# Moving the cast of the queries' high half from GpSimd to VectorE, and the output bias to the end of GpSimd's batch

**Profiler page.** How to read it: one execution, slowest core, us unless ns; L and a number is a source line. 1 busy time by engine, 2 the same in 40 slices (tenths; PEclk the granted TensorE clock), 3 DMA queues, 4 the chain that set the end, 5 groups by cost and what they waited for, 6 DMA issues and landing times. The chain is left out here.

```text
span 1034.6 us, 17575 instructions
## 1 busy us (share of the span) xinstructions
PE 921.1 (89%) x5148; PEld 658.5 (64%) x5148; DVE 743.4 (72%) x1707; ACT 593.3 (57%) x1627; POOL 410.4 (40%) x293
## 2 busy tenths in 40 slices
PE   4677999999999999999999995762799999999998
PEld 2345665665665665665665563431699898998987
DVE  6756777777777777777777664526878878788784
ACT  2327877877977977977977976735323223232231
POOL 3963854854754764764674671000000000000000
PEclk9898999999999999999999998876799999999999
DMA  9175446546536536536536525573011111111111
GB/s 274 46 176 129 121 125 140 138 116 151 133 110 162 127 104 168 129 96 174 121 109 165 123 77 135 175 238 131 21 63 48 53 61 61 61 42 59 61 41 41
DMA packets 54589, 116.55 MB, mean 113 GB/s; under 512 B 11992, under 2 KB 20568, under 8 KB 54296
## 3 DMA queue, kind: packets, MB, share of 16 engines
q1 hardware_dynamic: 53416, 115.29, 40.3%
q10 hardware_dynamic: 816, 0.79, 0.3%
q0 software_dynamic: 320, 0.02, 0.2%
HBM read 47.24 MB, written 17.30 MB: 62 GB/s over the span
## 5 line engine op out<-in xcount | busy, mean ns | idle before, releaser
L512 POOL TENSOR_TENSOR vs<-vs,neg_half 128x16 f32<-128x16 f32 x66 | 198.7, 3027 | 191.0 <-DVE vs L1015 190.6
L887 ACT ACTIVATE sc<-sc,nm 128x240 f32<-128x240 f32 x512 | 226.7, 463 | 24.8 <-DVE ed L1057 24.8
L1052 DVE TENSOR_REDUCE pm<-sc 128x64 f32<-128x1024 f32 x128 | 156.6, 1223 | 62.2 <-PE sc L717 60.4
L896 ACT ACTIVATE pt<-sc 128x1024 f32<-128x1024 f32 x128 | 124.2, 1024 | 42.6 <-PE sc L738 42.6
L1531 ACT ACTIVATE hb<-hb 128x352 f32<-128x352 f32 x64 | 31.9, 498 | 187.1 <-DVE hb L1587 187.1
L717 PE MATMUL sc<-KS,QS 96*128 96x256 f32 x512 | 103.0, 324 | 29.8 <-ACT sc L887 28.2
L668 PE MATMUL ring<-wq,xT 128*128 128x512 f32 x256 | 118.8, 607 | 9.2 <-ACT xT L864 4.2
L717 PEld LDWEIGHTS sc<-KS,QS 96*128 96x128 f32 x512 | 73.0, 194 | 81.1 <-ACT sc L887 61.9
L770 PE MATMUL ring<-wo,ot 128*128 128x512 f32 x256 | 122.2, 602 | 0.7 <-DVE ot L1108 0.7
L887 ACT ACTIVATION_READ_ACCUMULATOR sc<-sc,nm 128x1 f32 x512 | 121.0, 236 | 0.0
L738 PE MATMUL sc<-QS,KS 100*128 100x256 f32 x512 | 82.2, 303 | 12.6 <-DMA QS<-s_lo 11.5
(11 more groups left out here) (154 smaller groups left out, 1850.3 us busy)
## 6 DMA issues: line engine op xcount, KB each, us to landing
QS<-q_hi SPq DMA_DIRECT2D x128, 128.0 KB, 2.3
KS<-k_hi SPq DMA_DIRECT2D x128, 128.0 KB, 2.3
xin<-in_x_dram SPq DMA_DIRECT2D x16, 512.0 KB, 3.4
QS<-q_lo SPq DMA_DIRECT2D x64, 128.0 KB, 2.3
KS<-k_lo SPq DMA_DIRECT2D x64, 128.0 KB, 2.3
xres<-in_x_dram SPq DMA_DIRECT2D x16, 512.0 KB, 3.3
x_scratch<-xres SPq DMA_DIRECT2D x16, 512.0 KB, 3.9
x<-x_scratch SPq DMA_DIRECT2D x16, 512.0 KB, 3.2
```

What stands on the lines that cost most here:

```text
L512: pool.tensor_tensor(w, w, neg_half[0:rows, :], ALU.pow).then_inc(rstd, 1)
L887: last = act.activation(s, s, ACT.Exp, bias=nm[:, t, h:h + 1], accum_out=den[:, t, h:h + 1])
L896: act.activation(pt[g % 2][:, (p % 2) * 2:(p % 2) * 2 + 2, :], sc[p % 2][:, :, :], ACT.Exp).then_inc(sc_evac[p % 2], 1)
L1052: dve.tensor_reduce(pieces, s.rearrange("p h (c n) -> p h c n", n=DCA), AX_X, ALU.max, negate=True).then_inc(g_max, 1)
```

**Starting point.**

| | before |
|---|---|
| time, median of 3 executions | 1037.52 us (1036.41 to 1038.14) |
| the profiled execution: time / span | 1036.41 us / 1034.6 us |
| TensorE busy | 921.1 us (89%) |
| VectorE busy | 743.4 us (72%) |
| ScalarE busy | 593.3 us (57%) |
| GpSimd busy | 410.4 us (40%) |
| granted TensorE clock, mean | 0.960 |

**Task.**

```python
q = _ln((x @ Wq + bq).reshape(b, s1, H, HD), qn_w, qn_b)       # 16 heads of 32
k = _ln(kv[..., :HD], kn_w, kn_b); v = kv[..., HD:]            # from y_main @ Wk, y_main @ Wv
ctx     = softmax(q k^T * SCALE) v                             # 240 keys
ctx_dca = softmax(q k_dca^T * SCALE) v_dca                     # 16 keys
x = x + (ctx + ctx_dca) @ Wo + bo
x = x + ffn(_layernorm(x))                                     # top 2 of 6 experts, gelu
```

**Patch.** The cast `q_hi <- qf` goes from GpSimd, where it was the last operation of a batch (or the first of `p2`), to VectorE, where it follows `group_max(b, 1)` (or opens `p2`). VectorE gets the waits that go with it at the end of its step, and GpSimd loses them. The output bias of batch b goes from GpSimd's next step, behind `q_low` and `dca_keys`, to the end of its step of batch b, ahead of them.

```diff
--- before.py
+++ after.py
@@ -516,16 +516,6 @@
             wait(pool, k_lo_rdy, m)
             pool.tensor_copy(kf[:, :, KEYS:TOK], kdT[:, :, bass.ts(m, DCA)]).then_inc(kd_rdy, 1)
 
-        def q_made(step, m):
-
-            for name in ("QT0", "QT1"):
-                wait_evac(pool, step, name, m - 2)
-            wait(pool, q_in, STACKED * m)
-
-        def q_high(m):
-
-            pool.tensor_copy(q_hi[:, :, :], qf[:, :, :]).then_inc(q_hi_rdy, 1)
-
         def q_low(m):
 
             pool.wait_ge(q_hi_rdy, m + 1)
@@ -546,14 +536,6 @@
                 pool.tensor_tensor(values, values, w.unsqueeze(2).broadcast_to(values.shape),
                                    ALU.mult).then_inc(k_norm, 1)
 
-        def output_bias(m):
-
-            pool.wait_ge(r_ld, 16 * (m + 1))
-            pool.wait_ge(wo_ld, 32)
-            pool.tensor_tensor(xres[:, :, :], xres[:, :, :],
-                               bo_b[:, :].unsqueeze(1).broadcast_to([P, T, D]),
-                               ALU.add).then_inc(res_rdy, 1)
-
         def row_root(m):
 
             pool.wait_ge(ln_ag, T * (m + 1))
@@ -566,17 +548,11 @@
                 row_root(0)
                 small_loads()
             if step in KEYED:
-                if step == "p2":
-                    q_made("p1", 0)
-                    q_high(0)
                 q_low(b + 1)
                 if step == "p2":
                     for j in range(2):
                         wait_evac(pool, "p2", f"KD{j}", -1)
                 dca_keys(b + 1)
-            if step in WOUT:
-                output_bias(b - 1)
-            if step in KEYED:
                 k_low(b + 1)
             if step in PROJ:
                 for k in range(T):
@@ -590,12 +566,15 @@
             if step == "p1":
                 for c in range(ND):
                     root(4 + c, 4 + c, P)
-            if step in PROJ and step != "p1":
-                q_made(step, b + 2)
             if step in STATS and step != "p0":
                 row_root(b + 4)
-            if step in PROJ and step != "p1":
-                q_high(b + 2)
+            if step in ATTN:
+
+                pool.wait_ge(r_ld, 16 * (b + 1))
+                pool.wait_ge(wo_ld, 32)
+                pool.tensor_tensor(xres[:, :, :], xres[:, :, :],
+                                   bo_b[:, :].unsqueeze(1).broadcast_to([P, T, D]),
+                                   ALU.add).then_inc(res_rdy, 1)
 
         walk(pool, body)
 
@@ -1094,6 +1073,11 @@
             bank = wait_full(dve, step, f"K{c}", b)
             dve.tensor_tensor(by_head(kb[0:ROWS[c], c, :]), by_head(bank[0:ROWS[c], :]),
                               kv_half(bkv_b[0:ROWS[c], :], 0), ALU.add).then_inc(taken(step, f"K{c}"), 1)
+
+        def q_high(m):
+
+            wait(dve, q_in, STACKED * m)
+            dve.tensor_copy(q_hi[:, :, :], qf[:, :, :]).then_inc(q_hi_rdy, 1)
 
         def k_high(step, b):
 
@@ -1162,7 +1146,10 @@
                     dca_bias(dk[:, c * D:(c + 1) * D], f"DK{c}", 0)
                     sum_squares(4 + c, 4 + c, dca_values(c))
                 row_stats(2)
+                for name in ("QT0", "QT1"):
+                    wait_evac(dve, step, name, b)
             if step == "p2":
+                q_high(0)
                 for c in range(ND):
                     dca_bias(vdca[:, c, :], f"DV{c}", 1)
                 for c in range(ND):
@@ -1199,6 +1188,8 @@
                     residual(step, b, t)
                 return
             group_max(b, 1)
+            if keyed:
+                q_high(b + 1)
             for k in (2, 3, 4):
                 group_max(b, k)
             if keyed:
@@ -1248,6 +1239,9 @@
             ctx_out(step, b, 3)
             wait_evac(dve, step, "PV3", b)
             carry_wait(dve, scratch).then_inc(ctx_rdy, 1)
+            if proj:
+                for name in ("QT0", "QT1"):
+                    wait_evac(dve, step, name, b)
 
         walk(dve, body)
```

**Forecast.** TensorE was taken to set the pace in steady attention, with no change there; the opening's 2.9 us and the clock's 0.3 us gave 1037.5 - 3.2 = 1034.3 us, between 1031.0 and 1037.6 us.

**Effect.** Change in run time: +0.96%.

The changed kernel took 1047.65 us (median of 6 executions, 1044.93 to 1048.72), beside 1037.68 us for the kernel before on the same chip: a ratio of 1.0096, 95% interval 1.0082 to 1.0110. It is about 10 us slower, where 3.2 us less had been forecast. The two profiled executions lie further apart, 12.3 us by their spans (1034.6 and 1046.9 us), as that of the kernel before was its fastest.

A forecast was written before the change was run, and what follows sets the result against it.

The forecast's parts named there:

- The price of the cast on VectorE: Steady attention batches: the cast moved to VectorE costs 0.69 us, as the like cast of the keys does.
- The rival: Steady batches: GpSimd's two-input operations hold the cast, or waits delay maxima; 4.5 us over 15 batches, 1038.8 us; slower: 0.11.
- The cast fills a wait of 0.65 us ahead of the third maximum: Steady batches, VectorE's wait for TensorE: the cast fills it, shifting the chain about 0.1 us inside 0.3 us of slack.
- GpSimd gains nothing in the steady batches: Steady batches: one 1.03 us cast less gains nothing; the bias delays the low half 1.3 us, behind 5.04 us of issues.
- The opening, a gain of 2.9 us: Before the first maximum: earlier query transfers bring the load of x forward, until query normalisation bounds at about 71.0 us.
- A softer fall of the clock: Opening: a shorter TensorE gap may soften the clock's fall, put at another 0.3 us.

**Why the prediction was wrong.**

The main cause: for 14 of the 16 batches the cast of the queries' high half, now on VectorE, ran beside GpSimd's two-input output bias, which the same change had moved to just that moment. The cast ended only 0.55 us after the end of the bias, and took 1.17 to 2.15 us, where it takes 0.68 us alone. It stands between two maxima of the scores, so the exponentials and the next scores came later, and the steady period went from 38.34 to 39.31 us. With the bias put back alone the kernel took 1035.67 us and every cast 0.66 to 0.68 us; with the bias moved alone it took 1037.26 us, as before. Neither move alone made the kernel slower; together they cost about 12 us against the first of these kernels, 10 us against the kernel before.

Point by point:

- **The price of the cast on VectorE, 0.69 us by the like cast of the keys: this step failed, and decided the result.** The 0.69 us was read from a cast of the keys that never has the output bias beside it. The change moved both operations, and their new places had to be laid over each other: before, GpSimd's last root ended at 233.3 us of one steady batch and VectorE's second maximum at 234.1 us. A bias of 2.36 us started right after the root lies from 233.3 to 235.6 us, across the whole place of the cast. Measured with the bias beside it, the cast took 1.17 to 2.15 us, and the period grew by 0.97 us, where the forecast was no change. The two rows of the kernel before (the last root of GpSimd, and the end of VectorE's second maximum):

```profile
232.57 0.70 POOL L562 TENSOR_TENSOR rs<-rs,neg_half 128x2 f32<-128x2 f32 x1
...
233.84 0.22 DVE L1057 TENSOR_TENSOR ed<-sc,pm 128x64 f32<-128x64 f32 x1
```

- **The rival had the right mechanism and the wrong price.** It named a cast held up by GpSimd's two-input operations and allowed 0.3 us a batch, 1038.8 us in all. The rows allowed a hold up to the end of the bias, 1.5 us (234.1 to 235.6 us), less the 0.3 us of slack at ScalarE. Measured were 0.97 us a batch over 14 batches. The chance given, 0.11 for slower, was too small for something that no row of the kernel before could exclude.
- **The cast fills a wait of 0.65 us ahead of the third maximum and a slack of 0.3 us takes up the rest: nearly right for the cast alone.** With the bias back in its place the period was 38.52 us, 0.19 us over that of before. That is up to 2.6 us of unforecast cost for VectorE's added work and waits; by the medians, against the kernel with only the first cast moved, it is 1.0 us (1035.67 and 1034.70 us). A part of it shows ahead of the second maximum: VectorE sat idle there without a wait that the profile names (an "issue") for 0.36 to 0.41 us in four batches of the kernel before, and for 0.54 to 0.59 us in the same four and 0.21 us in a fifth with the cast on VectorE, 0.9 us in all.
- **GpSimd gains nothing in the steady batches, and the bias ahead of the low half costs nothing: right.** With the bias moved alone, the ratio was 1.0 (0.999 to 1.0009). In the changed kernel the low half's transfers still came right behind the issues of the high half (4.99 us from 357.39 us, then 362.42 us).
- **The opening, a gain of 2.9 us: right mechanism, oversized.** The load of x was issued 3.1 us earlier and VectorE's wait for it, 2.89 us, was gone. But the step had the low half of the queries and the key cast 1.0 us earlier and the sync queue 3.5 to 4 us ahead: the high half's transfers were issued 4.1 us earlier, while the low half began at 50.61 in place of 50.77 us and the key cast at 53.50 in place of 53.45 us, which left the loads 3.1 us. And the normalisation of the queries ended at 71.95, not at 71.0 us. About 0.6 us of that was there at 40 us already, ahead of any changed instruction; another 0.6 us is the cast itself, which VectorE now does before it frees a bank that TensorE's key transposes wait for (they start 1.2 us later than before, at 47.35 us). The statistics started 1.9 us earlier and the first steady key cast 1.5 us. Moved alone, this first cast gave 1034.70 us, a ratio of 0.9966, near the forecast 1034.3 us; that is in part chance, as its trace shows the first maximum only 2.1 us earlier.
- **A softer fall of the clock, 0.3 us: wrong.** The granted clock between 80 and 90 us rose from 0.67 to 0.84, but between 70 and 80 us it fell from 0.98 to 0.70, and between 90 and 100 us from 0.84 to 0.78: the fall came earlier and not less. TensorE's gap of 4.64 us ahead of a group of scores did shrink, to 0.60 us, but another one, ahead of the query transposes that wait for VectorE's normalisation, grew from 1.44 to 3.24 us, and the clock now fell behind that one (1.00 up to 72 us, 0.50 from 74 to 80 us). The 0.3 us had no row behind it.

On the mechanism: a maximum over one element in place of the cast, reading and writing the same tiles, took 1.19 to 1.21 us in every batch, beside the bias too, and the kernel took 1039.41 us. So the bias holds the fast form of the cast, which does the same 1024 elements in 0.68 us. By the Trainium skill, SBUF — State Buffer, section "SBUF: two separate sides", VectorE in a two-port mode and GpSimd share a pair of ports as an exclusive lock, and whoever starts first keeps it for the whole instruction while the other is blocked. The ends of the cast agree: the bias had started first in each of the fourteen batches, and the cast ended 0.55 or 0.56 us after it. The casts of the opening do not agree with it for every operation of GpSimd: one of 0.68 us, at 76.49 us, lay wholly inside a root of GpSimd (exponent -0.5 on 112x16 elements, 74.76 to 77.66 us), which reads SBUF too. Here the measurement decides: the 128x1024 addition held the cast, the root did not. That a lock on ports is the reason was not measured; the runs show which pair of operations collides and which form of the cast escapes.

The Trainium skill, VectorE: DVE Perf Modes, section "Mode 2×_2P — use both read ports for one tensor", says that this mode is for single-source operations with operands in SBUF and gives two results a cycle. The 0.68 us of the cast beside the 1.21 us of the one-element maximum agree with such a mode in the cast.

**What to carry to other kernels.**

Before moving a fast single-input copy or cast to VectorE, lay the new timelines of VectorE and GpSimd over each other: beside a large two-input GpSimd operation it may last until that operation is over (here 1.17 to 2.15 us in place of 0.68). A duration read where GpSimd was idle is then no price. If the two must overlap, a form at half the speed can be the faster one (1.21 us in every batch), but it is better to move one of them: with the bias back in its old place the kernel gained 12 us.

**What was not expected of the hardware.**

Three things. First, the hold was complete: where 1.5 us of the bias was left when the cast began (315.78 us), the cast took 2.07 us, and its end came 0.55 or 0.56 us after the bias in all fourteen batches. Second, GpSimd's roots, on 16 elements a partition and about 3 us each, did not hold the casts of 0.66 and 0.68 us that lay among them in the opening. Third, GpSimd itself paid nothing: the bias took 2.37 us beside the held cast (medians), 2.36 us in the kernel before and 2.38 us where it was moved alone, with no cast of VectorE beside it.
